# A two-layer graph network on one core: the adjacency cast to float16 in DRAM and loaded transposed in the second layer

**Profile.** How to read it: one execution, slowest core, us unless ns; L and a number is a source line. 1 busy time by engine, 2 the same in 40 slices (tenths; PEclk the granted TensorE clock), 3 DMA queues, 4 the chain that set the end, 5 groups by cost and what they waited for, 6 DMA issues and landing times.

```text
span 2913.5 us, 81852 instructions
## 1 busy us (share of the span) xinstructions
PE 2850.9 (98%) x27656; PEld 2095.8 (72%) x27656; DVE 2299.8 (79%) x4839; ACT 2286.8 (78%) x3970; POOL 1492.3 (51%) x904
## 2 busy tenths in 40 slices
PE   8999999999999999999999999999999999989999
PEld 4447777777777777777777777777777777745555
DVE  2368888888888888888888888888888888845555
ACT  3258888888888888888888888888888888845654
POOL 0016666666666666666666666665666666500000
PEclk9999999999999999999999999999999999999999
DMA  6628877777777777777777777777777777655764
GB/s 196 152 53 158 150 155 156 155 156 155 152 150 151 152 153 152 152 152 152 157 155 156 155 155 157 155 153 147 149 151 151 152 153 154 123 187 189 262 260 154
DMA packets 1206276, 460.88 MB, mean 158 GB/s; under 512 B 1161936, under 2 KB 1183696, under 8 KB 1200080
## 3 DMA queue, kind: packets, MB, share of 16 engines
q1 hardware_dynamic: 1206224, 460.23, 71.9%
HBM read 166.46 MB, written 16.78 MB: 63 GB/s over the span
## 4 chain that ended last, share of the span: by engine, by line
PE 86%; SPq 4%; DMA 3%; DVE 2%; issue 2%; POOL 1%; ACT 1%; DVEq 0%; POOLq 0%; ACTq 0%
PE banks L534 27%; PE banks L565 14%; PE banks L574 14%; PE banks L554 13%; PE banks L701 8%; PE banks L509 4%; PE banks L690 2%; PE banks L591 2%; PE banks L669 2%; SPq L318 1%; PE banks L518 1%; DMA flank<-in_adj_dram 1%; DVE addmask L940 1%; SPq L314 1%; POOL prob L454 1%
## 5 line engine op out<-in xcount | busy, mean ns | idle before, releaser
L955 DVE CUSTOM_DVE_ANT_0 prob<-banks,addmask 128x1024 f32<-128x1024 f32 x1024 | 1245.5, 1219 | 204.2 <-PE banks L534 150.8
L758 ACT ACTIVATE prob<-prob,neg_max 128x1024 f32<-128x1024 f32 x1024 | 1168.0, 1152 | 24.4 <-DVE neg_max L962 24.2
L454 POOL TENSOR_TENSOR prob<-prob,flank 128x1024 f16<-128x1024 f32 x512 | 1096.7, 2142 | 128.2 <-ACT flank L765 87.8
L448 POOL CAST flank<-prob 128x1024 f16<-128x1024 f32 x256 | 265.5, 1037 | 868.4 <-ACT prob L758 868.4
L967 DVE TENSOR_TENSOR probT<-banks,probT 128x512 f16<-128x512 f32 x1024 | 676.2, 681 | 31.7 <-ACT probT L770 31.7
L534 PE MATMUL banks<-kstack,q_hi 128*128 128x512 f16 x2048 | 609.4, 379 | 29.7 <-DVE chunk_max L955 28.0
L534 PE MATMUL banks<-kstack,q_lo 128*128 128x512 f16 x2048 | 609.1, 379 | 0.0
L565 PEld LDWEIGHTS banks<-vstack,probT 128*128 128x128 f16 x8192 | 510.0, 98 | 124.1 <-issue 10.1
L565 PE MATMUL banks<-vstack,probT 128*128 128x128 f16 x8192 | 583.1, 219 | 3.1 <-DVE probT L967 2.7
L770 ACT ACTIVATE probT<-banks 128x512 f16<-128x512 f32 x1024 | 554.9, 596 | 33.4 <-PE banks L554 1.0
L574 PE MATMUL banks<-vstack,crossT 128*128 128x128 f16 x8192 | 541.8, 219 | 4.0 <-DMA crossT<-prob 4.0
(11 more groups left out here) (80 smaller groups left out, 1593.4 us busy)
## 6 DMA issues: line engine op xcount, KB each, us to landing
flank<-in_adj_dram SPq DMA_DIRECT2D x128, 512.0 KB, 4.3
addmask<-in_adj_dram SPq DMA_DIRECT2D x16, 2048.0 KB, 7.7
flank<-in_adj_dram SPq DMA_DIRECT2D x16, 2048.0 KB, 9.6
q_planes<-vstack SPq DMA_DIRECT2D x8, 1024.0 KB, 5.8
q_hi<-q_planes SPq DMA_DIRECT2D x128, 64.0 KB, 2.4
q_lo<-q_planes SPq DMA_DIRECT2D x128, 64.0 KB, 2.3
kstack<-vstack SPq DMA_DIRECT2D x16, 512.0 KB, 8.1
crossT<-flank SPq DMA_TRANSPOSE x512, 3.3
```

Of the source, the lines that this page charges most:

```text
L448: pool.tensor_copy(high_plane[:, 1, :], prob[:, h % 2, 3 * CHUNK:N]).then_inc(plane_high_ready[1], 1)
L454: pool.tensor_tensor(low_plane(h, i), prob[:, h % 2, first:first + CHUNK], high_plane[:, i, :], ALU.subtract).then_inc(plane_low_ready[i], 1)
L758: act.activation(cols, cols, ACT.Exp, bias=neg_max[:, h % 2:h % 2 + 1], accum_out=chunk_sum[:, h % 2, c:c + 1]).then_inc(exp_ready, 1)
L955: dve.tensor_tensor_reduce(prob[:, h % 2, cols], score_ps[c % 2].rearrange("p b n -> p (b n)"), addmask[:, cols], 1.0, LOWEST, ALU.add, AL ...
```

**Starting point.**

| what | value |
|---|---|
| time, median of 3 runs | 2917.34 us (2916.22 to 2918.56) |
| the profiled execution's own time | 2915.26 us |
| its span | 2913.5 us |
| PE busy | 2850.9 us (98%) |
| DVE, ACT, POOL busy | 79%, 78%, 51% |
| SP's hardware DMA queue, share of 16 engines | 71.9% |
| chain that ended last | PE 86%; SPq 4%; DMA 3%; DVE 2%; issue 2%; POOL 1%; ACT 1% |

**Reference program.**

```python
# x: (4096, 256)   adj: (4096, 4096) of 0.0 / 1.0, float32
# layer 0: q, k, v of 8 heads x 64
scores = q @ k.T * 64**-0.5 + 0.01 * eye - 1e16 * (1 - maximum(adj, eye))
x = layernorm(x + sum_over_heads(softmax(scores) @ v @ Wo[h]))
# layer 1
deg = adj.sum(axis=1, keepdims=True) + 1e-5
out = (adj / deg) @ x @ W_neigh.T + b_neigh + x @ W_self.T + b_self
x = layernorm(x + relu(out))
```

**Change tried.** During the heads, POOL issues one DMA for each tile that casts the tile's adjacency rows from float32 to float16, from DRAM to DRAM. In the second layer SP loads each tile's float16 rows with a DMA transpose, into four buffers; the conversion, the PE transposes and the copies out of PSUM are gone. Each block's single matmul over 512 columns becomes two, over 258 columns (high part and two columns of ones) and 256 columns (low part), with the same weights; the column of ones yields the degree, which DVE reads from PSUM.

```diff
+    adj16 = nc.dram_tensor("adj16", [N, N], F16, kind="Internal").ap()
...
-        adj32 = [addmask[:, :], flank[:, :]]
+        NT = 4
+        adjT = [(addmask, flank)[i // 2][:, (i % 2) * N // 2:(i % 2 + 1) * N // 2].bitcast(F16).rearrange(
+            "p (m q) -> p m q", q=P) for i in range(NT)]
...
+        DW = D + 2
+        gsplit = vflat[:, 0:T * (D + DW)].rearrange("p (t n) -> p t n", t=T)
+        g_hi, g_ones, g_lo = gsplit[:, :, 0:D], gsplit[:, :, D:DW], gsplit[:, :, DW:DW + D]
...
         # SP
+            sp.wait_ge(adj_cast, 16 * T)
...
+            for i in range(NT):
+                sp.dma_start_transpose(adjT[i], adj16_rows[i]).then_inc(adjT_loaded[i], 16)
+
+            def next_adj(quad, i):
+                sp.wait_ge(agg_done, NT * quad + i + 1)
+                sp.dma_start_transpose(adjT[i], adj16_rows[NT * quad + i + NT]).then_inc(adjT_loaded[i], 16)
...
         # POOL
+            def cast_adj(t):
+
+                if later(t, 1):
+                    pool.wait_ge(adj_cast, 16 * t)
+                pool.dma_start(adj16_rows[t], adj_rows[t], max_dma_last_dim=8192).then_inc(adj_cast, 16)
+
             def slot(t, h):
...
+                if h == 2 and later(t, 0):
+                    cast_adj(t)
                 if live(g1):
                     plane_high(g1, h1)
...
         # PE
-            def turn_adj(t, i, k):
...
-                for b in range(8):
-                    m = 8 * k + b
-                    mm = pe.transpose(bank[:, b * P:(b + 1) * P], adj16[i][:, m * P:(m + 1) * P],
-                                      ident16[:, :])
...
-                    mm = pe.matmul(banks[:, 4 + i, :], adjT[i][:, m * P:(m + 1) * P],
-                                   gsplit[:, m].rearrange("p s d -> p (s d)"),
-                                   start=(m == 0), stop=(m == T - 1))
...
+            def aggregate(t, i):
+                hi, lo = banks[:, 4 + 2 * (i % 2), 0:DW], banks[:, 5 + 2 * (i % 2), 0:D]
+                for m in range(T):
+                    pe.matmul(hi, adjT[i][:, m, :], gsplit[:, m, 0:DW], start=(m == 0), stop=(m == T - 1))
+                    mm = pe.matmul(lo, adjT[i][:, m, :], g_lo[:, m, :], start=(m == 0), stop=(m == T - 1))
+                mm.then_inc(agg_done, 1)
...
+            def quad_of(quad, first=False):
+                for i in range(NT):
+                    t = NT * quad + i
+                    pe.wait_ge(adjT_loaded[i], 16 * (quad + 1))
+                    if not (first and i < 2):
+                        pe.wait_ge(neigh_ready, t - 1)
+                    aggregate(t, i)
...
         # ACT
-                act.activation(adj16[i], adj32[i], ACT.Copy, accum_out=deg_raw[i]
-                               ).then_inc(adj16_ready, 1)
...
         # DVE
             def degree(t, i):
...
+                dve.wait_ge(agg_done, t + 1)
+                dve.tensor_scalar(deg[i], banks[:, 4 + 2 * i, D:D + 1], DEG_EPS, None, ALU.add).then_inc(deg_ready, 1)
+                dve.wait_ge(deg_ready, t + 1)
                 dve.reciprocal(inv_deg[i], deg[i]).then_inc(inv_deg_ready, 1)
...
+            def tile(t, i, stored):
+                degree(t, i)
+                neighbours(t, i)
+                add_and_relu(t, i)
+                normalise(t, i, stored)
```

More of the change, by code:

```diff
@@ L122, in gnn_two_layers @@
         self_term = kflat[:, 2 * T * D:4 * T * D].bitcast(F32).rearrange("p (t d) -> p t d", d=D)
-        gsplit = vflat[:, 0:2 * T * D].rearrange("p (t s d) -> p t s d", t=T, s=2)
-        adj16 = [vflat[:, 2 * T * D + i * N:2 * T * D + (i + 1) * N] for i in range(2)]
-        adjT = [vflat[:, 2 * T * D + (2 + i) * N:2 * T * D + (3 + i) * N] for i in range(2)]
+        DW = D + 2
+        gsplit = vflat[:, 0:T * (D + DW)].rearrange("p (t n) -> p t n", t=T)
+        g_hi, g_ones, g_lo = gsplit[:, :, 0:D], gsplit[:, :, D:DW], gsplit[:, :, DW:DW + D]
         pflat = prob[:, :, :].rearrange("p a n -> p (a n)")
@@ L154, in gnn_two_layers @@
         eps_col = carve(5988, 1)
-        deg_raw = [carve(5990 + i, 1) for i in range(2)]
-        deg_part = [carve(5992 + NC * i, NC) for i in range(2)]
-        ident16 = carve(6016, P // 2).bitcast(F16)
         banks = ctx.enter_context(nc.psum_tensor("banks", [P, 8, 512], F32))
@@ L209, in gnn_two_layers @@
         y_last_loaded, w1_loaded = sem("y_last_loaded"), sem("w1_loaded")
-        adj1_loaded = [sem(f"adj1_loaded_{i}") for i in range(2)]
+        adj_cast = sem("adj_cast")
+        adjT_loaded = [sem(f"adjT_loaded_{i}") for i in range(NT)]
         out_stored = [sem(f"out_stored_{i}") for i in range(2)]
@@ L214, in gnn_two_layers @@
             sem("stats_ready"), sem("mv_ready"), sem("std_ready"), sem("inv_std_ready"), sem("normed"))
-        eps_ready, bias_ready, ident16_ready = sem("eps_ready"), sem("bias_ready"), sem("ident16_ready")
+        eps_ready, bias_ready, ones_ready = sem("eps_ready"), sem("bias_ready"), sem("ones_ready")
         g_hi_ready, g_lo_ready = sem("g_hi_ready"), sem("g_lo_ready")
@@ L219, in gnn_two_layers @@
             sem("hT_made"), sem("hT_ready"), sem("linear_made"), sem("self_ready"))
[L221 to L225, removed]
+        agg_done, agg_lo_ready, deg_ready, inv_deg_ready, neigh_ready, z_step = (
+            sem("agg_done"), sem("agg_lo_ready"), sem("deg_ready"), sem("inv_deg_ready"), sem("neigh_ready"),
+            sem("z_step"))
         std1_ready, out_ready = sem("std1_ready"), sem("out_ready")
@@ L231, in gnn_two_layers @@
         out_rows = out.rearrange("(t p) d -> t p d", p=P)
+        adj16_rows = adj16.rearrange("(t p) m -> t p m", p=P)
         PAIRS = H // 2
@@ L387, in _ @@
                              ).then_inc(y_loaded[i], 16)
+            store_tile(T - 1)
+            sp.wait_ge(y_stored, 16 * T)
+            sp.dma_start(h32[:, T - 1, :], scratch_rows[T - 1]).then_inc(y_last_loaded, 16)
+            sp.wait_ge(adj_cast, 16 * T)
             sp.wait_ge(masked_ready, T * H * NC)
-            sp.dma_start(adj32[0], adj_rows[0]).then_inc(adj1_loaded[0], 16)
             sp.wait_ge(mask_ready, T * NC)
@@ L393, in _, with store_out @@
                 sp.wait_ge(crossed[i], 32 * T * H)
[L394 to L402, removed]
-                    else:
[L404 to L417, removed]
+            for i in range(NT):
[3 more added lines that the diff above has]
+                sp.dma_start_transpose(adjT[i], adj16_rows[NT * quad + i + NT]).then_inc(adjT_loaded[i], 16)
+            def store_out(quad, i):
+                sp.wait_ge(out_ready, NT * quad + i + 1)
+                sp.dma_start(out_rows[NT * quad + i], o_tile[i % 2]).then_inc(out_stored[i % 2], 16)
+            next_adj(0, 0)
+            next_adj(0, 1)
+            for i in range(2, NT):
+                next_adj(0, i)
+                store_out(0, i - 2)
+            with sp.Fori(1, T // NT - 1) as quad:
+                for i in range(NT):
+                    next_adj(quad, i)
+                    if i < 2:
+                        store_out(quad - 1, i + 2)
+                    else:
+                        store_out(quad, i - 2)
+            for i in range(2, NT):
+                store_out(T // NT - 2, i)
+            for i in range(NT):
+                store_out(T // NT - 1, i)
             for i in range(2):
@@ L671, in _ @@
                     mm.then_inc(linear_made, 1)
-            def turn_adj(t, i, k):
[L676 to L687, removed]
-                for b in range(8):
-                    m = 8 * k + b
-                    mm = pe.transpose(bank[:, b * P:(b + 1) * P], adj16[i][:, m * P:(m + 1) * P],
-                                      ident16[:, :])
-                mm.then_inc(adjT_made, 1)
@@ L694, in aggregate @@
[L694 to L700, removed]
-                    mm = pe.matmul(banks[:, 4 + i, :], adjT[i][:, m * P:(m + 1) * P],
-                                   gsplit[:, m].rearrange("p s d -> p (s d)"),
-                                   start=(m == 0), stop=(m == T - 1))
-                if k == 3:
-                    mm.then_inc(agg_done, 1)
@@ L707, in _ @@
[L707 to L710, removed]
-            pe.wait_ge(g_lo_ready, T)
[L713 to L726, removed]
+            def aggregate(t, i):
[4 more added lines that the diff above has]
+                mm.then_inc(agg_done, 1)
@@ new lines, in _ @@
+            pe.wait_ge(g_lo_ready, T)
+            pe.wait_ge(ones_ready, 1)
+            def quad_of(quad, first=False):
+                for i in range(NT):
+                    t = NT * quad + i
[3 more added lines that the diff above has]
+                    aggregate(t, i)
+            quad_of(0, first=True)
+            with pe.Fori(1, T // NT) as quad:
+                quad_of(quad)
@@ L827, in deviations @@
                                ).then_inc(std_ready, 1)
[L829 to L835, removed]
             act.wait_ge(eps_ready, 1)
@@ L849, in _ @@
                     act.wait_ge(linear_made, t)
```

(83 more changed lines are left out.)

**After the run.** Change in run time: +3.9%.

The changed kernel takes 3028.01 us (median; 3023.84 to 3036.27) against 2917.26 us before: a ratio of 1.0391, 95% interval 1.0378 to 1.0404. It is slower by some 111 us; the two profiled spans, 2913.5 and 3028.6 us, lie 115 us apart. The stages of these spans say where.

What follows compares the result with a forecast made beforehand. The prediction took TensorE to set the pace in both the heads and the second layer. From 2917 us it took 51 us for the second layer and added 26 us for the heads, giving 2892 us, range 2857 to 2985.

Steps and rivals of the forecast that it cites:

- The second layer: Second layer: without transposes, 64 matmuls of about 109 ns take 7.0 us a tile instead of 8.70, saving 54 us before allowance.
- an allowance: Second layer: 0.1 us a tile allowed because no row shows a DRAM source, leaving 51 us of gain.
- The loads keep up: Second layer: transposed loads of 6.0 us plus a 0.34 us store per tile stay below TensorE's 7.0 us, narrowly.
- Shared evenly, the cast should delay the transposes by about 3.3 us: Heads: cast and transposes share the queues evenly; 0.8 us a tile reaches TensorE, 26 us over 32 tiles.
- a slack of 2.5 us: Heads: a low-part transpose issued at 1511.72 lands 3.2 us later and is wanted at 1517.44, about 2.5 us spare.
- The 5.4 us of the engines' time that I gave a cast: Heads: each tile's cast reads 2 MB, about 5.4 us of all queues, already three quarters busy.
- the strongest way to the other side: Heads: the cast's 5.4 us go ahead of transposes whole; 2.9 us stall in each of 32 tiles, 93 us, 2959 us total.

**Why the prediction was wrong.**

The prediction was 2892 us, faster by 25 us; the kernel came out slower, at 3028.01 us. The main cause of the outcome is the cast from float32 to float16 in the heads: each cast holds up a small transpose that TensorE waits for. With 31 of the 32 casts left out, and all else of the change kept, the kernel took 2871.08 us. So the casts cost 157 us, while the second layer gave back about 49 us.

**The second layer: right.** The step was that 64 matmuls of about 109 ns would replace 32 matmuls of 512 columns and 32 transposes, 7.0 us a tile instead of 8.70 us, 51 us in all after an allowance. Measured: 7.13 us a tile, and the stage is 49 us shorter (284.3 to 235.3 us).

**The loads keep up: right.** I reckoned 6.0 us of the DMA engines for each transposed 1 MB, from the transposes out of SBUF. The DMA view of the changed kernel's last stage, 2700 to 3000 us (count, us from issue to landing), has

```profile
addmask<-adj SPq DMA_TRANSPOSE x16, 6.7
flank<-adj SPq DMA_TRANSPOSE x16, 6.7
```

6.7 us to landing from a source in DRAM, and PE waits for none of them. SP's queue was busy for 76.6% of 2820 to 2990 us, 5.5 us for each tile of 7.13 us with its store, where my sum had 6.3.

**"Shared evenly, the cast should delay the transposes by about 3.3 us": the step that failed.** The sum let a low part (the DMA transpose of a low float16 part in the heads, for which PE waits) come 3.3 us late beside a cast. Of this it took off a slack of 2.5 us, the time between a low part's landing and PE's need of it, so that 0.8 us a tile, 26 us in all, reached TensorE. The DMA engines do not share their time evenly between the cast and the transposes. They share it by packets: in 1561 to 1563 us there were 92 packets of either, which were 96.8% of the engines' time for the cast and 8.8% for the transposes. The Trainium skill says so much in "DMA: Bandwidth & Descriptors", section "Queues, rings and completion order": an engine goes round the queues that have work and changes only between packets. The trace agrees with the turns, by 92 and 92; what the profile counts as a packet need not be the page's packet. A low part issued 0.54 us behind the cast therefore waited until the cast was through: it landed 10.32 us after its issue and not 3.2 as before the change, so it came 7.1 us late where I had put 3.3. The slack, which I had read as 2.5 us at another head, was larger there (10.32 - 3.2 - 3.35 leaves 3.8 us), but far too small: PE stood for 3.35 us in that tile, and for 105 us more in the whole run than with 31 casts left out. The 5.4 us of the engines' time that I gave a cast were a little low too: a cast's packets took 6.1 us (6.4% of 3028.6 us for 32 of them). The prediction named the right mechanism as the strongest way to the other side, the cast going ahead whole, with 2.9 us of stall a tile and 93 us in all. That stall was near the measured one; its 2959 us were too low because the next term was missing there too.

**The term that was missing: the clock.** After the stall of that tile TensorE ran at a granted clock of 0.60 for 4 us (1568 to 1572 us), mostly at its lower level of 1.2 GHz. That followed most of the stalls, though not all: behind one of 3.33 us that ended at 1492.02 the clock was granted in full. Over the run the granted clock fell from 0.998 to 0.979. Against the run with 31 casts left out (0.997) that is about 55 us by the clock, and 52 us by TensorE's busy time (2854.9 against 2802.4 us for the same matmuls), on top of the 105 us of stalls. The prediction's sum had no such term. Stalls and clock together, 157 to 160 us, cover the 157 us.

**What the other runs add.** With the whole cast cut into eighths, one in each slot, the kernel took 2923.59 us: the same bytes cost 52 us instead of 157. Two halves of long pieces in one slot cost 134 us (3004.69 us), the same halves in two slots 90 us (2960.77 us). So the cost is not the bytes but how much of the cast stands ahead of a transpose at once, and how much slack that transpose has. Pieces a quarter as long, at the same two slots, saved only 13 us more (2948.03 us): the stalls behind the first halves fell by 23 us, those behind the second rose by 11. GpSimd's time to issue is not it either: eight issues a tile were faster than one.

The slack differs from head to head, which the kernel before already showed. These are issue and use of the second low part of the third, the fourth and the seventh head of one tile:

```profile
1468.82 1.29 SPq L318 DMA_TRANSPOSE crossT<-prob  x1
...
1475.72 1.06 PE L574 MATMUL banks<-vstack,crossT 128*128 128x128 f16 x16
...
1479.51 1.28 SPq L318 DMA_TRANSPOSE crossT<-prob  x1
...
1484.50 1.06 PE L574 MATMUL banks<-vstack,crossT 128*128 128x128 f16 x16
...
1506.46 1.29 SPq L318 DMA_TRANSPOSE crossT<-prob  x1
...
1510.85 1.06 PE L574 MATMUL banks<-vstack,crossT 128*128 128x128 f16 x16
```

With 3.2 us to landing, that leaves 3.7, 1.8 and 1.2 us. The whole cast hit the third head, the roomiest of the three. The second of two halves hit the fourth. With eighths, of PE's 42.7 us of waits for low parts 26 us stood at the seventh head and 13 us at the eighth.

**What stays open.** Two halves of short pieces took 2912.41 us when the second left 7 us after the first, but 2948.03 us at the starts of two slots; the traces suggest that what counts is whether a low part is issued right behind, but no run moved the issue alone. Nor did a run change the length of the pieces alone, with everything behind it at the same times.

**What to carry to other kernels.**

A background DMA is priced by what it makes late, not by its bytes: find the transfer on the critical path that is in flight beside it, and assume that its small packets stand behind the large ones one for one, until the large ones are through. Spread such a transfer in doses below the slack, and read the slack in the tightest slot and not in one. Placing a dose where no urgent transfer follows looks worth a try, though it was not tested alone here. Stalls of TensorE of some 3 us can be paid again by the slower clock behind them: here 52 to 55 us on top of 105. With two long halves in two slots PE waited 79.3 us in 68 stalls, 1.2 us each on average, and the clock of the run stayed at 0.996.

**What the runs showed of the hardware.**

- Two queues with work had equal numbers of packets served, 92 to 92 in 2 us, although the packets differ in size (256 bytes against 4096 written).
- GpSimd's second DMA right behind the first waited 6.38 us before it was issued when each had 512 pieces, while with 128 pieces each it left at once in 27 of 32 tiles.
- SP's own issue of a transpose took longer too, while the cast was in flight and just behind it (the cast landed 9.9 us after 1557.14): the high part at 1563.47 us took 2.38 us and the low part at 1565.98 us took 3.07 us, against 1.23 us for such a transpose before the change. The Trainium skill, "DMA: Bandwidth & Descriptors", section "Issuing engines are not separate DMA queues", states that DMAs from any engine end on the same 16 engines and interleave; the trace agrees, as in 1561 to 1563 us the cast's queue and SP's took 96.8% and 8.8% of the same 16 engines' time.

```profile
1563.47 2.38 SPq L318 DMA_TRANSPOSE crossT<-flank  x1
1565.98 3.07 SPq L322 DMA_TRANSPOSE crossT<-prob  x1
```
